# First layer of a two-layer language model: q and k kept as two fp32r terms, projection tile by tile, attention scores of two heads side by side

**Trace summary.** The page is one execution under the profiler, slowest core; times in us unless marked ns, Lnnn a source line. Parts: engine busy times, 40 slices in busy tenths (PEclk is TensorE's granted clock), DMA queues, the critical chain, the costliest instruction groups (busy, mean ns, idle before and its releaser), DMA issues. The chain is left out here.

```text
span 1984.9 us, 32827 instructions
## 1 busy us (share of the span) xinstructions
PE 1348.3 (68%) x9797; PEld 1064.1 (54%) x9798; DVE 1010.3 (51%) x1870; ACT 636.0 (32%) x1271; POOL 720.9 (36%) x596
## 2 busy tenths in 40 slices
PE   0476637999998837154441896466059879999997
PEld 0255524556555725143331675446059868887886
DVE  0688836676665464657773554635124323333332
ACT  0032213566556312132220443122014323433333
POOL 6166643555552011124337002001730034454453
PEclk9677877999999878677775998777569989999999
DMA  1023337999994000033332440220000074435431
GB/s 27 18 83 112 114 114 167 255 253 248 256 253 114 6 6 0 17 106 106 101 99 56 109 106 9 77 77 6 6 11 32 33 239 102 111 69 156 111 54 27
DMA packets 161664, 190.87 MB, mean 96 GB/s; under 512 B 27029, under 2 KB 137053, under 8 KB 161605
## 3 DMA queue, kind: packets, MB, share of 16 engines
q1 hardware_dynamic: 133044, 129.24, 23.4%
q0 software_dynamic: 28560, 60.91, 12.2%
HBM read 112.89 MB, written 78.25 MB: 96 GB/s over the span
## 5 line engine op out<-in xcount | busy, mean ns | idle before, releaser
L1122 DVE TENSOR_REDUCE att_top<-att_psA 128x2 f32<-128x1024 f32 (+8 forms) x256 | 245.2, 986 | 186.5 <-PE att_psA L998 118.7
L1092 ACT ACTIVATE att_prob<-att_psB 128x512 f32<-128x512 f32 (+4 forms) x464 | 231.8, 536 | 137.4 <-PE att_psB L1017 71.3
L2175 POOL DMA_INDIRECT out<-ffn1c_y,ffn1c_table x72 | 114.2, 1587 | 180.0 <-ACT ffn1c_y L2288 109.5
L997 PE MATMUL att_psA<-att_ka,att_qa 96*128 96x384 bf16 (+3 forms) x512 | 125.2, 309 | 33.3 <-POOL att_mask_kNone L913 30.9
L1016 PE MATMUL att_psB<-att_qa,att_ka 98*128 98x256 bf16 (+3 forms) x512 | 128.9, 304 | 3.7 <-ACT att_prob L1092 1.8
L1050 PE MATMUL att_psO<-att_prob,att_vu 128*32 128x128 f32 (+7 forms) x1408 | 106.0, 405 | 35.1 <-ACT att_prob L1092 35.0
L2164 POOL DMA_INDIRECT ffn1c_rows<-normed_rows,ffn1c_table x72 | 70.9, 985 | 152.6 <-DVE ffn1c_gate L2336 128.1
L2316 DVE TENSOR_TENSOR ffn1c_hid<-ffn1c_psG,ffn1c_sil 128x512 f32<-128x512 f32 x72 | 49.8, 692 | 143.9 <-PE ffn1c_psG L2216 143.9
L2216 PE MATMUL ffn1c_psG<-ffn1c_w_h,ffn1c_xh 128*128 x288 | 98.1, 422 | 10.4 <-DVE ffn1c_xl L2307 5.0
L998 PE MATMUL att_psA<-att_mask_qNone,att_idb 128*128 128x128 bf16 x512 | 101.2, 225 | 0.0
L1017 PE MATMUL att_psB<-att_mask_kNone,att_idb 128*128 128x128 bf16 x512 | 98.9, 221 | 0.0
(11 more groups left out here) (365 smaller groups left out, 3700.9 us busy)
## 6 DMA issues: line engine op xcount, KB each, us to landing
prep_raw<-in_w_all POOLq DMA_DIRECT2D x27, 512.0 KB, 6.8
experts_hi<-prep_hi POOLq DMA_DIRECT2D x27, 512.0 KB, 3.4
experts_lo<-prep_lo POOLq DMA_DIRECT2D x27, 512.0 KB, 4.3
ffn1c_w_h<-experts_hi SPq DMA_DIRECT2D x8, 1536.0 KB
ffn1c_w_l<-experts_lo SPq DMA_DIRECT2D x8, 1536.0 KB
qkv_near<-near_keys SPq DMA_DIRECT2D x32, 320.0 KB, 4.4
v_rows<-qkv_vaug SPq DMA_DIRECT2D x8, 1024.0 KB, 4.8
att_vu<-v_rows SPq DMA_DIRECT2D x32, 256.0 KB, 3.6
```

The costliest lines, as they stand in the source:

```text
L997: pe.matmul(out, q, ka[0:KROWS, u.buf, h, 0:cols], start=True, stop=True)
L1092: act.activation(dst, src, ACT.Exp, scale=0.25).then_inc(s["exp"], 1)
L1122: dve.tensor_reduce(dst, src, AX.X, ALU.max).then_inc(s["max"], 1)
L2175: pool.indirect_dma_start(out=rows_out, in_=y[:, t.buf, :], in_offset=None, out_offset=bass.IndirectOffsetOnAxis(ap=table[:, t.value:t.val ...
```

**Starting point.**

- median of 3 runs: 1988.45 us
- profiled execution: 1986.95 us, its span 1984.9 us
- granted TensorE clock, mean: 0.845
- instructions: 32827
- busy: TensorE, VectorE, ScalarE, GpSimd: 1348.3, 1010.3, 636.0, 720.9 us

**Computes.**

```python
h = tok(x)                                  # embedding rows @ W2 + b2 + positions
h = h + attn0(layernorm(h))                 # changed: first layer's attention
h = h + ffn0(layernorm(h))                  # squared-relu experts
h = h + attn1(layernorm(h))                 # windowed attention
h = h + ffn1(layernorm(h))                  # 8 SwiGLU experts, top 2, and a shared one

def attn0(x):
    Q, K, V = (x @ W.T for W in (W_Q, W_K, W_V))      # (B, S, 256) -> (B, 16, S, 16)
    Q, K = Q * cos + flip(Q) * sin, K * cos + flip(K) * sin
    scores = where(causal, Q @ K.T / sqrt(16), -inf)
    return (softmax(scores) @ V) @ W_O.T
```

**Patch.** In the projection q and k are kept as two fp32r terms instead of three bf16 ones. The loop is unrolled by tiles of 128 tokens, every PSUM tile has two buffers, ScalarE applies the normalisation. In attention the heads lie in pairs on partitions 0 to 47 and 64 to 111 (two terms of 16 rows and one of them again); each pair of score matmuls goes to the two halves of the array's rows. A, B and the turn of the maxima share one ring of three double banks. The causal mask of A is added by two matmuls of 64 rows each; that of B is left out and the upper triangle of the probabilities is set to zero by GpSimd instead. ScalarE's queue moves the maxima. The weight pieces are tied to the stages. The host reorders the columns of W_Q and W_K. The diff, cut:

```diff
+        psT, psQ, psV, psR = (k.ps(name, [P, 2, 512]) for name in ("psT", "psQ", "psV", "psR"))
...
+            def turn_back(m):
+                pe.wait_ge(s["rot3"], m + 1)
+                if m >= 2:
+                    pe.wait_ge(s["l"], m - 1)
+                for c in range(4):
+                    mm = pe.transpose(psR[:, m % 2, P * c:P * (c + 1)], qkr[:, m % 2, P * c:P * (c + 1)], ident[:])
+                mm.then_inc(s["R"], 1)
+            turn(0)
+            pe.wait_ge(s_wt, len(ws) + 1)
+            for m in range(NT):
+                if m + 1 < NT:
+                    turn(m + 1)
+                pe.wait_ge(s["xTl"], m + 1)
+                if m >= 2:
+                    pe.wait_ge(s["rot1"], m - 1)
+                n = 0
+                for x, w in split_passes(xTh, xTl, ws[0]["hi"], ws[0]["lo"]):
                     for c in range(KD):
+                        mm = pe.matmul(psQ[:, m % 2, :], x[:, m % 2, c, :], w[:, c, :], start=(n == 0), stop=(n == 5))
+                        n += 1
+                mm.then_inc(s["q"], 1)
+                if m >= 2:
+                    pe.wait_ge(s["vs"], m - 1)
+                n = 0
+                for x, w in split_passes(xTh, xTl, ws[1]["hi"], ws[1]["lo"]):
+                    for c in range(KD):
+                        mm = pe.matmul(psV[:, m % 2, 0:D], x[:, m % 2, c, :], w[:, c, :], start=(n == 0), stop=(n == 5))
+                        n += 1
+                mm.then_inc(s["v"], 1)
+                if m >= 1:
+                    turn_back(m - 1)
+            turn_back(NT - 1)
...
+            def high_qk(m):
+                b, i = divmod(m, TG)
+                act.wait_ge(s["R"], m + 1)
+                if b >= 2:
+                    act.wait_ge(s_out[b % 2], 16 * 3 * (b // 2))
+                act.copy(part[:, b % 2, :, 0, P * i:P * (i + 1)], psR[:, m % 2, :].rearrange("p (c n) -> p c n", n=P)
+                         ).then_inc(s["h"], 1)
+            normed(0)
+            normed(1)
+            high_x(0)
+            act.wait_ge(s["ones"], 2)
+            for m in range(NT):
+                b, i = divmod(m, TG)
+                if m + 2 < NT:
+                    normed(m + 2)
+                if m + 1 < NT:
+                    high_x(m + 1)
+                act.wait_ge(s["q"], m + 1)
+                if m >= 2:
+                    act.wait_ge(s["rot2"], m - 1)
+                act.copy(qk[:, m % 2, :], psQ[:, m % 2, :]).then_inc(s["qs"], 1)
+                act.wait_ge(s["v"], m + 1)
+                if b >= 2:
+                    act.wait_ge(s_vout[b % 2], 16 * (b // 2))
+                act.copy(vaug[:, b % 2, i, :, 0:DK], psV[:, m % 2, 0:D].rearrange("p (h d) -> p h d", d=DK)
+                         ).then_inc(s["vs"], 1)
+                if m >= 1:
+                    high_qk(m - 1)
+            high_qk(NT - 1)
...
+            for m in range(NT):
+                pool.wait_ge(s["qs"], m + 1)
+                if m >= 2:
+                    pool.wait_ge(s["rot3"], m - 1)
+                src = qk[:, m % 2, :].rearrange("p (h u d) -> p h u d", u=2, d=DK // 2)
+                dst = rot[:, m % 2, :].rearrange("p (h u d) -> p h u d", u=2, d=DK // 2)
+                for u in range(2):
+                    sn = sin_sb[:, m % TG, 8 * u:8 * u + 8].unsqueeze(1).to_broadcast([P, 2 * H, DK // 2])
+                    ins = pool.tensor_tensor(dst[:, :, u, :], src[:, :, 1 - u, :], sn, ALU.mult)
+                ins.then_inc(s["rot2"], 1)
...
+            low_x(0)
+            for m in range(NT):
+                if m + 1 < NT:
+                    low_x(m + 1)
+                if m >= 1:
+                    turned(m - 1)
+                dve.wait_ge(s["qs"], m + 1)
+                if m >= 2:
+                    dve.wait_ge(s["R"], m - 1)
+                cs = cos_sb[:, m % TG, :].unsqueeze(1).to_broadcast([P, 2 * H, DK])
+                dve.tensor_tensor(qkr[:, m % 2, :].rearrange("p (h d) -> p h d", d=DK),
+                                  psQ[:, m % 2, :].rearrange("p (h d) -> p h d", d=DK), cs, ALU.mult).then_inc(s["rot1"], 1)
+                if m >= 1:
+                    low_qk(m - 1)
+            turned(NT - 1)
+            low_qk(NT - 1)
...
+def pair_order(n_units):
+    out = []
+    for u in range(n_units + 4):
+        for n in range(6):
+            if u < n_units:
+                out.append((u, "A", u, n))
+            if 0 <= u - 2 < n_units:
+                out.append((u, "B", u - 2, n))
+            if n == 1 and 0 <= u - 1 < n_units:
+                out.append((u, "TOP", u - 1, 0))
+    return out
...
+        psS = k.ps("psS", [P, RING, 2, 512])
...
+            piece, n_pieces = split
+            for u in range(NU + 4):
+                if u < n_pieces:
+                    piece(pool, u)
+                v = u - 2
+                if 0 <= v < NU:
+                    for j, through in enumerate((2, 4, 5, 6)):
+                        tri = prob[:, v % 2, :, START[j]:START[j] + P]
+                        pool.wait_ge(s["exp"], 6 * v + through)
+                        pool.affine_select(out=tri, in_=tri, compare_op=ALU.is_ge, fill=0.0, base=0,
+                                           pattern=[[0, HG], [1, P]], channel_multiplier=-1).then_inc(s["tri"], 1)
...
+                for g in range(2):
+                    r = 64 * g
+                    qs, ks = (x[b, c, r:r + 64].rearrange("(h d) t n -> h d t n", d=DK) for x in (q_dram, k_dram))
+                    for dst, src, first in ((qa, qs, 0), (ka, ks, 1)):
+                        sp.dma_start(dst[r:r + 32, at].bitcast(F32), src.rearrange("h d t n -> (d t) h n")).then_inc(done, 16)
+                        sp.dma_start(dst[r + 32:r + QROWS, at].bitcast(F32),
+                                     src[:, :, first].rearrange("h d n -> d h n")).then_inc(done, 16)
...
+            def bank_free(kind, v, n):
+                at = place[kind, v, n]
+                if at >= RING:
+                    before, w, m = order[at - RING][1:]
+                    if before == "A":
+                        pe.wait_ge(s["max"], 6 * w + m + 1)
+                    elif before == "B":
+                        pe.wait_ge(s["exp"], 6 * w + m + 1)
+                    else:
+                        pe.wait_ge(s["topT"], MROWS * w + MROWS)
+                return at % RING
+            def query_scores(u, n):
+                bank = bank_free("A", u, n)
+                if n == 0 and u % 2 == 0:
+                    pe.wait_ge(s_load[ring(u)], 16 * 8 * (u // 2 // RING + 1))
+                i = (0, 1, 2, 2, 3, 3)[n]
+                cols = P * (i + 1)
+                for q in (range(2) if n < 2 else (n % 2,)):
+                    col = 256 * q if n < 2 else 0
+                    head = 2 * (u % 2) + q
+                    for g in range(2):
+                        r = slice(64 * g, 64 * g + QROWS)
+                        pe.matmul(psS[:, bank, g, col:col + cols], qa[r, ring(u), head, P * i:P * (i + 1)],
+                                  ka[r, ring(u), head, 0:cols], start=True, stop=True, tile_position=(64 * g, 0),
+                                  skip_group_check=True)
+                    for part in range(2):
+                        for g in range(2):
+                            r = slice(64 * g, 64 * g + 64)
+                            mm = pe.matmul(psS[:, bank, g, col + cols - P:col + cols], half[r, part, :], shut[r, part, :],
+                                           start=False, stop=True, tile_position=(64 * g, 0), skip_group_check=True)
+                mm.then_inc(s["scoresA"], 1)
+            def key_scores(v, n):
+                bank = bank_free("B", v, n)
+                if n == 0:
+                    pe.wait_ge(s_m_in[v % 2], 32 * (v // 2 + 1))
+                j = (0, 0, 1, 1, 2, 3)[n]
+                cols = S - P * j
+                for q in (range(2) if n >= 4 else (n % 2,)):
+                    col = 256 * q if n >= 4 else 0
+                    head = 2 * (v % 2) + q
+                    for g in range(2):
+                        r = slice(64 * g, 64 * g + QROWS + MROWS)
+                        mm = pe.matmul(psS[:, bank, g, col:col + cols], ka[r, ring(v), head, P * j:P * (j + 1)],
+                                       qa[r, ring(v), head, P * j:S], start=True, stop=True, tile_position=(64 * g, 0),
+                                       skip_group_check=True)
+                mm.then_inc(s["scoresB"], 1)
...
+            def between(u):
+                if 0 <= u - 4 < NU:
+                    turn_out(u - 4)
+                if 0 <= u - 3 < NU:
+                    values(u - 3)
+            pe.wait_ge(s_copied, 32)
+            for u in range(NU + 4):
+                at = 0
+                for kind, v, n in stages[u]:
+                    if kind == "TOP":
+                        turn_top(v)
+                    elif n == 2 and not at:
+                        between(u)
+                        at = 1
```

(168 more changed lines are left out.)

207 lines of the change are left out of this document (175 added, 32 removed).

**Predicted.** The prediction took single-buffer chaining to bound the projection and TensorE the attention. Savings of 64 (projection), 29 (attention) and 7 us (setup) sum to 100 us, giving 1888 us, range 1835 to 1945.

**After the run.** Run time went up by 2.0%.

The kernel after takes 2026.3 us (median of 8 runs, 2024.78 to 2030.67) against 1987.97 us for the kernel before: ratio 1.0196, 95% interval 1.0185 to 1.0207. It is 38 us slower, where 100 us less was forecast. Its profiled execution has a span of 2018.4 us and a mean granted clock of 0.809.

The account below looks back on a forecast made before the run.

Parts of the forecast that it names:

- The projection: First layer's projection: chain through single buffers sets the pace; dropped splits and doubled PSUM tiles give 64 us less.
- the 3.9 us itself: Projection: expected time a tile after the change, against 5.9 us before; work per tile on TensorE was 3.9 us.
- a better clock: Projection: a fuller TensorE should get a better clock than 0.76; no size given.
- work per tile was 4.5 us on VectorE: Projection before the change: VectorE's work a tile, 4.5 us, part of which the change removes.
- TensorE bounds the attention, and halved scores free it: Attention: TensorE, 9.5 us of a 10.4 us unit, bounds it; pairing heads should halve the score matmuls; 29 us less.
- the first part of the case against: Attention: paired matmuls run one after the other, part of a 12.7 us unit; chance of slower 0.05.
- 9.5 us a unit: Attention: expected unit length after the change, against 10.4 us before.
- ScalarE's in-order wait for a transfer: Attention: ScalarE gets the maxima's transfers and waits in order for one; no size given.
- the worst case: Attention: serial pairs, ring, ScalarE's wait and GpSimd's selects make a unit 12.7 us, 73 us more; chance of slower 0.05.
- The 0.9 us a unit that was to be gained: Attention: 0.9 us less in each of 32 units, 29 us less in all.
- The setup: Setup of the attention: loses its 7 us fill on GpSimd, so 7 us less.

**Why the prediction was wrong.**

**The main cause.** The kernel got 38 us slower, although its projection got 95 us shorter, because the attention got 109 us longer: its units now wait for their row maxima to go through DRAM and back. TensorE stood still 101 us for them, where it had waited 1.1 us before. With the maxima's transfers left out after the sixth of 32 units the kernel took 1933.7 us, 93 us less; with all of them kept, the scores that need them computed one unit later, and the queries and keys loaded unit by unit, it took 1905.2 us. The later scores alone gave 1983.4 us: the wait for the maxima went from 101 to 5.5 us, but 64 us of waiting for the queries and keys came in its place. The trip is long because it goes beside the other traffic: its small transfers, one of 16 KB out and two of 8 KB back, landed between 1.4 and 8.9 us after issue, longest right after the 1.5 MB of queries and keys of two units had been sent for. Without those loads the wait was 53 us instead of 101. The rest stands beside the weight pieces, 1.5 MB a unit in three transfers: with the loads left out, TensorE's wait fell from mostly 1 to 3 us a unit to 0.3 to 0.5 once the last piece was through. Issuing the trip up to 4.7 us earlier changed TensorE's wait by nothing (101.6 us) and the time by 10 us: in a unit with such a burst of loads it took 8.9 us for the first half alone. In the kernel before, the way out had taken 4.4 to 6.8 us, and TensorE had come for the maxima just late enough. The Trainium skill, "DMA: Bandwidth & Descriptors", section "Issuing engines are not separate DMA queues", says that transfers started by ScalarE, SyncE or GpSimd run on the same 16 DMA engines and interleave; the trace agrees: the maxima had ScalarE's queue to themselves and still took up to 8.9 us.

**The projection: right, too small.** The forecast was 3.9 us a tile and 64 us less; measured were 3.15 us and 95 us less. The term that was mis-sized is the 3.9 us itself. It is about TensorE's busy time a tile at the old clock of 0.76 (127 us for 32 tiles); the forecast named a better clock but gave it no price. At a clock of 0.99 nearly as many matmuls (564 records, 576 before) took 94 us of a stretch of 100, which is 3.0 us a tile, and TensorE is now full. The other term, "work per tile was 4.5 us on VectorE", took busy time for work. Before, VectorE's instructions were stretched: the normalisation of 128x256 took 1.92 us on average and 0.41 at best, the product with the cosines 1.16 us. After, with the normalisation on ScalarE, the products read from PSUM and GpSimd's two long splits gone, VectorE needs 2.3 us a tile (71.75 us in 100). What each of the three brought was not tried.

**"TensorE bounds the attention, and halved scores free it": the step that failed.** The halving came, or nearly: a pair of score matmuls of 512 columns on the two halves of the rows is followed by the next group after 0.24 us, the next such pair of that unit after 0.34, where a single pass of 512 columns in the projection takes 0.23 us. In the timeline after:

```profile
393.36 0.40 PE L1285 MATMUL att_psS<-att_ka,att_qa 48*128 48x512 f32 x2
...
393.60 0.29 PE L1291 MATMUL att_psS<-att_shut,att_half 64*128 64x128 bf16 x4
```

So the first part of the case against, that paired matmuls run one after the other, is refuted by the trace. But TensorE was not what a unit waited for any more. The forecast of 9.5 us a unit named ScalarE's in-order wait for a transfer and gave it no price; TensorE's own wait for the way back was not in the sum at all, and it came to 101 us, 3.2 us a unit. Measured were 13.9 us a unit, beyond even the 12.7 us of the worst case. The forecast put that case at about 1995 us (its own terms, 64 and 7 us less and 73 more, give 1990), and put it together from parts that mostly did not show: pairing and GpSimd's selects cost nothing visible (TensorE waited 1.9 us in all for a select), and of ScalarE's wait earlier sending won back 10 us.

**The 0.9 us a unit that was to be gained** was missing even without the trip: 10.41 us a unit, the length of before. With the value product split into four parts between the score steps a unit fell to 9.3 us and the kernel without the trip from 1933.7 to 1906.7 us. While the product stood alone, VectorE waited 3.2 us a unit for TensorE; split, it waited 2.2. The clock rose with the split from 0.87 to 0.98, and what each of the two brought is open. That the ring of three banks, shared by both kinds of scores, is what keeps TensorE from working further ahead was not tried.

**The setup: wrong sign.** 7 us less was forecast for the fill that GpSimd no longer makes. From the end of the projection to the first value copy it took 24 us more. The fill was not gone: VectorE makes it now, in six pieces of 1.76 us, and the first queries and keys are sent for only after the first two. The DMA engines are 0.91 busy there (191 to 240 us) and TensorE waits 28 us for the copy of the masks, which was issued after the first loads of queries and keys.

```profile
201.67 1.76 DVE L1445 MEMSET att_ka<- 32x2048 f32 x1 [7.57 <-PEq L243]
...
205.71 0.34 SPq L1237 DMA_DIRECT2D att_qa<-q_parts  x1
...
220.72 0.47 PE L1285 MATMUL att_psS<-att_ka,att_qa 48*128 48x128 f32 x2 [27.96 <-DMA att_shut<-att_shut]
```

Of the 24 us, 9.6 lie before the first scores and 14.5 behind them, where TensorE waits 10.6 us for the first maxima. What each part costs was not tried.

**The clock was lower as well.** Over the middle of the attention (330 to 500 us) the granted clock was 0.75 (of 2.4 GHz), against 0.87 without the trip and 1.00 before the change. It is low behind the long stops: just before one of 7 us TensorE's weight loads took 0.09 us each, just after it 0.16 us. But it had fallen in the same way at 384 us, with no wait over 0.7 us since 377 us:

```profile
383.59 0.19 PEld L1285 LDWEIGHTS att_psS<-att_ka,att_qa 48*128 48x128 f32 x2
...
384.18 0.32 PEld L1306 LDWEIGHTS att_psS<-att_qa,att_ka 50*128 50x128 f32 x2 [0.30 <-DVE att_top L1421]
...
395.80 0.19 PEld L1285 LDWEIGHTS att_psS<-att_ka,att_qa 48*128 48x128 f32 x2
...
403.31 0.32 PEld L1306 LDWEIGHTS att_psS<-att_qa,att_ka 50*128 50x128 f32 x2 [7.22 <-issue]
```

With the loads of queries and keys left out, TensorE's stops for the maxima were 1.6 us a unit in the middle and the unit 3 us longer than without any trip, at a clock of 0.76. How much of the lost time is the clock and how much the stops no run separates.

**What to carry to other kernels.**

A round trip through DRAM inside a pipeline is priced by the longest landing of a small transfer under the stage's full traffic, not by a lone one: give it a whole stage, and look in the old trace for how much time it had there. Here it had had 8.9 us in one unit of the old kernel, with little to spare: in two units TensorE waited even there, 0.4 and 0.7 us. Split a burst so that it does not stand in front of such a trip. When an engine is freed, ask first which transfer or buffer then ends the wait; a shorter matmul gains nothing behind it.

**What the runs showed that was not expected.**

- The same VectorE instruction took very different times beside GpSimd. Rows of the projection before, as groups by line and shape (busy us, mean ns, idle before), and of its timeline:

```profile
L215 DVE TENSOR_SCALAR qkv_xn<-m_res,qkv_ln_mv,qkv_ln_rstd 128x256 f32 x28 | 52.1, 1922 | 0.0
L419 DVE TENSOR_TENSOR qkv_qkr<-qkv_qk,qkv_cos 128x512 f32<-128x512 f32 x32 | 37.0, 1155 | 7.0 <-ACT qkv_qk L351 7.0
```

```profile
258.65 4.12 POOL L390 TENSOR_TENSOR qkv_part<-qkv_rest,qkv_part 128x2048 bf16<-128x2048 f32 x1
259.71 3.61 DVE L419 TENSOR_TENSOR qkv_qkr<-qkv_qk,qkv_cos 128x512 f32<-128x512 f32 x1 [3.71 <-ACT qkv_qk L351]
```

  The product with the cosines, with both inputs in SBUF, began during GpSimd's split and lasted until just after its end, 3.6 us; in the kernel after, with one input in PSUM, it took 0.68 us on average. The Trainium skill, "SBUF — State Buffer", section "Who interferes with whom", says that a VectorE instruction with two SBUF inputs contends with a GpSimd instruction that reads SBUF; this row agrees.
- Without the trip the DMA engines are nearly full in this attention: 0.99 busy at 251 GB/s. That this is a floor was not shown: with the value product in parts as well they moved 268 GB/s (1.02 busy) and a unit got shorter.
